# One two-level pipeline loop: four reorderings across TensorE, VectorE and ScalarE in a fused transformer kernel

**Profiler page.** How to read it: one execution, slowest core, us unless ns; L and a number is a source line. 1 busy time by engine, 2 the same in 40 slices (tenths; PEclk the granted TensorE clock), 3 DMA queues, 4 the chain that set the end, 5 groups by cost and what they waited for, 6 DMA issues and landing times.

```text
span 1092.5 us, 19916 instructions
## 1 busy us (share of the span) xinstructions
PE 937.5 (86%) x4896; PEld 709.9 (65%) x4897; DVE 634.6 (58%) x2281; ACT 399.6 (37%) x984; POOL 392.8 (36%) x442
## 2 busy tenths in 40 slices
PE   2689999899999998999999986999999999999600
PEld 1568787687776776777777765666666666666400
DVE  7565564524434335687888886755555555555456
ACT  4133322213222234554657642453333333333200
POOL 6700000000000001165655666565566666665500
PEclk9899989989999999796989995799999999999855
DMA  9200199999999609111111121232222222222297
GB/s 268 61 6 7 32 270 227 226 220 222 219 217 218 135 12 225 50 48 42 56 45 49 55 67 62 78 96 73 76 76 78 78 76 72 80 76 73 76 280 204
DMA packets 110320, 123.68 MB, mean 113 GB/s; under 512 B 11773, under 2 KB 100649, under 8 KB 109675
## 3 DMA queue, kind: packets, MB, share of 16 engines
q1 hardware_dynamic: 92526, 92.88, 37.7%
q0 software_dynamic: 13824, 27.21, 7.6%
q10 hardware_dynamic: 3904, 2.78, 1.0%
HBM read 45.79 MB, written 76.15 MB: 112 GB/s over the span
## 4 chain that ended last, share of the span: by engine, by line
PE 68%; DVE 15%; issue 6%; DMA 5%; ACT 3%; POOL 2%; ACTq 0%; DVEq 0%; SPq 0%; POOLq 0%
PE wide L1338 15%; PE bank L1357 7%; PE wide L1134 7%; PE bank L1152 6%; PE wide L1005 4%; DMA out<-inner 3%; PE wide L1285 3%; PE bank L1347 3%; PE bank L1329 2%; PE bank L1011 2%; PE wide L1263 2%; PE bank L1143 2%; PE bank L1247 2%; PE bank L1055 1%; PE bank L1068 1%
## 5 line engine op out<-in xcount | busy, mean ns | idle before, releaser
L1338 PE MATMUL wide<-early,inner 97*128 (+1 forms) x512 | 193.3, 500 | 5.5 <-issue 5.1
L495 POOL TENSOR_TENSOR inner<-inner 113x384 f32<-113x384 f32 x16 | 16.0, 997 | 405.9 <-DVE inner L1914 405.8
L513 POOL DMA_INDIRECT slots<-rows,slot_s x128 | 125.7, 982 | 66.7 <-issue 34.2
L545 POOL DMA_INDIRECT ycomb<-inner,dest x116 | 116.8, 1007 | 54.4 <-issue 49.4
L1338 PEld LDWEIGHTS wide<-early,inner 97*128 97x128 f32 (+1 forms) x512 | 90.0, 192 | 53.0 <-issue 15.8
L1357 PE MATMUL bank<-early,inner 97*128 (+1 forms) x512 | 108.5, 334 | 0.7 <-DVE inner L2047 0.7
L798 ACT COPY inner<-bank 96x256 f32<-96x256 f32 x128 | 47.1, 368 | 148.8 <-PE bank L1329 148.7
L1134 PE MATMUL wide<-rows,xT 97*113 (+1 forms) x256 | 96.9, 502 | 1.9 <-issue 1.9
L2032 DVE COPY inner<-inner 128x1 f32<-128x1 f32 x116 | 17.9, 154 | 126.4 <-PE wide L1338 95.0
L556 POOL TENSOR_TENSOR inner<-inner 128x192 f32<-128x192 f32 x116 | 67.5, 581 | 64.2 <-ACT inner L805 35.7
L1357 PEld LDWEIGHTS bank<-early,inner 97*128 97x128 f32 (+1 forms) x512 | 80.9, 191 | 5.4 <-issue 2.2
(11 more groups left out here) (306 smaller groups left out, 1870.8 us busy)
## 6 DMA issues: line engine op xcount, KB each, us to landing
slots<-early SPq DMA_DIRECT2D x116, 388.0 KB, 10.9
inner<-slots SPq DMA_DIRECT2D x128, 97.0 KB
inner<-ycomb SPq DMA_DIRECT2D x16, 672.0 KB
early<-in_m SPq DMA_DIRECT2D x1, 4608.0 KB
rows<-in_x SPq DMA_DIRECT2D x4, 864.0 KB, 7.5
rows<-in_f SPq DMA_DIRECT2D x2, 1728.0 KB
out<-inner ACTq DMA_DIRECT2D x16, 168.0 KB
early<-in_m SPq DMA_DIRECT2D x1, 2304.0 KB
```

Of the source, the lines that this page charges most:

```text
L513: G.indirect_dma_start(out=slots_d, out_offset=bass.IndirectOffsetOnAxis(ap=slot_s[:, t, k:k + 1], axis=0), in_=rowbuf[:, slot, k, :], in_ ...
L545: G.indirect_dma_start(out=ycomb_d, out_offset=bass.IndirectOffsetOnAxis(ap=dest[:, slot, :], axis=0), in_=ys[:, slot % 2, :], in_offset=N ...
L1338: ins = pe.matmul(up[slot % 2][:, 0:2 * I1], xTm[0:nrow, slot % 2, k, :], m1[0:nrow, bass.ds(e, 1), k, :], start=(k == 0), stop=(k == 1))
```

**Old kernel.**

| what | value |
|---|---|
| median of 3 runs | 1095.13 us |
| the profiled execution's own time | 1094.75 us, span 1092.5 us |
| granted TensorE clock, mean over the span | 0.913 |
| joint loop: first and last start of `ttt_step` (L1953) | 421.2 and 662.7 us |
| starts of `ttt_step` in the middle of it | 535.03, 550.56, 567.63, 583.66, 599.96, 615.28 us |
| 598 to 614 us: PE, DVE busy, granted clock | 13.45 and 14.11 of 16 us, 1.00 |
| 566 to 582 us: the same | 14.80 and 12.69 of 16 us, 0.89 |
| 500 to 515 us: the same | 15.00 and 9.91 of 15 us, 0.50 |
| 421 to 680 us, TensorE waits for `rt_copy` (L785), for rt_rows (L767), for `ttt_step` (L1953) | 8.7, 7.7 and 3.5 us in total |

**Reference program.**

```python
# L1 attention, 12 heads of 16 channels (a test-time-training layer, one gradient step per image)
Z1 = XK @ W1 + b1
g = ln_fused_l2_bwd(Z1, XV - XK, gamma, beta) * eta / m
W1n, b1n = W1 - XK.T @ g, b1 - g.sum()
out = XQ + ln_fwd(XQ @ W1n + b1n, gamma, beta)
h = h + out @ proj_weight.T + proj_bias
# L1 ffn, 16 experts, 4 of them for each token
t = rmsnorm(layernorm(h)) * scale
vals, idx = top_k(t @ gate_w.T + gate_b, 4)
out = sum over the 4 of softmax(vals) * swiglu(t @ w1[e] + b1[e]) @ w2[e] + b2[e]
```

**Modification.** Four pieces of the joint loop change their place; no arithmetic is changed. TensorE's first product of `ttt_grad` (identity times w1c, into wide[1]) becomes `ttt_base` and is issued ahead of `rt_logits`. VectorE issues `ttt_step` ahead of `rt_place`. ScalarE's `scale_expert` pair goes from ahead of `rt_rows` to behind `ttt_keys`. The block table, three functions behind the step at t = 6, 7 and 8, becomes seven functions at t = 7 to 13, between `rt_spread` and `outer_spread`.

```diff
@@ ScalarE, joint loop
                 ttt_values(t)
                 ttt_keys(t)
+                if 6 <= t < 6 + E1 // 2:
+                    scale_expert(2 * t - 12)
+                    scale_expert(2 * t - 11)
                 if outer:
                     ttt_weights(t - 1)
...
                 if routed:
                     rt_residual(t - 3)
-                if 6 <= t < 6 + E1 // 2:
-                    scale_expert(2 * t - 12)
-                    scale_expert(2 * t - 11)
@@ TensorE
-            def ttt_grad(t):
+            def ttt_base(t):
 
                 when(pe, S["ttt_zh"], t)
                 when(pe, S["ttt_zsq"], t)
                 pe.matmul(wide[1][0:KA, 0, 0:2 * C].rearrange("p (i c) -> p i c", i=2), ident[0:KA, 0:KA],
                           w1c[:, :, :].rearrange("p (a m) c -> p a (m c)", a=1).broadcast_to([KA, 2, C]),
                           start=True, stop=False)
+
+            def ttt_grad(t):
+
                 pe.wait_ge(S["ttt_zz"], t + 1)
                 when(pe, S["rt_tTs"], t - 1)
...
                 after, outer, routed, written = t + 1 < PAIRS, 0 <= t - 1, 0 <= t - 3, 0 <= t - 2
+                if outer:
+                    ttt_base(t - 1)
                 if routed:
                     rt_logits(t - 3)
...
+            ttt_base(PAIRS - 1)
             rt_logits(PAIRS - 3)
             ttt_grad(PAIRS - 1)
@@ VectorE, the table (its 19 instructions are the same, in the same order)
-            def early_table():
...
-            def early_taken():
...
-            def early_rows():
...
+            early_parts = (early_count, early_blocks, early_ends, early_taken, early_expert_of, early_rows, early_list)
@@ VectorE, joint loop
                 if written:
                     ttt_add(t - 2)
                     ready.append(rt_spread(t - 2))
+                if 0 <= t - COUNTED - 4 < len(early_parts):
+                    early_parts[t - COUNTED - 4]()
                 if outer:
                     ready.append(outer_spread(t - 1))
...
                 weighted = ttt_inner(t)
                 if outer:
                     outer_sum(t - 1)
+                ttt_step(t, weighted)
                 if routed:
                     rt_place(t - 3, weighed)
-                ttt_step(t, weighted)
-                if t == COUNTED + 3:
-                    early_table()
-                if t == COUNTED + 4:
-                    early_taken()
-                if t == COUNTED + 5:
-                    early_rows()
```

More of the change, by code:

```diff
@@ L2074, in moe_gate_early, with early_count @@
                                        op0=ALU.add, op1=ALU.mult).then_inc(S["moe_p"], 1)
-            def early_table():
-                count, blocks, ends, ended, one, begins = (per_e[:, q, :] for q in range(6))
+            count, blocks, ends, ended, one, begins = (per_e[:, q, :] for q in range(6))
+            def early_count():
                 V.memset(done[:, 0, E1:E1 + 1], 0.0)
@@ L2081, in early_table, with early_blocks @@
                 link(V.scalar_tensor_tensor(out=count, in0=iota[:, 0:E1], scalar=float(-CAP), in1=base, op0=ALU.mult, op1=ALU.add))
+            def early_blocks():
                 link(V.tensor_copy(per_ei[:, 0, :], count))
@@ L2084, in early_table, with early_ends, early_taken @@
                 link(V.tensor_copy(blocks, per_ei[:, 1, :]))
+            def early_ends():
                 link(V.tensor_tensor_scan(ends, one, blocks, 0.0, ALU.mult, ALU.add))
-            def early_taken():
-                count, blocks, ends, ended, one, begins = (per_e[:, q, :] for q in range(6))
                 link(V.tensor_tensor(begins, ends, blocks, ALU.subtract))
                 link(V.tensor_scalar(begins, begins, -1.0, float(EARLY), ALU.mult, ALU.add))
+            def early_taken():
                 link(V.tensor_scalar(begins, begins, 0.0, None, ALU.max))
@@ L2094, in early_taken, with early_expert_of @@
                 link(V.tensor_tensor(done[:, 1, 0:E1], done[:, 0, 1:E1 + 1], done[:, 0, 0:E1], ALU.subtract))
+            def early_expert_of():
                 link(V.tensor_scalar(ended, ends, iota[:, E1:E1 + 1], None, ALU.is_le))
                 link(V.tensor_reduce(block_f[:, 0:1], ended, AX_X, ALU.add))
+                link(V.tensor_tensor(ended, ended, blocks, ALU.mult))
             def early_rows():
-                count, blocks, ends, ended, one, begins = (per_e[:, q, :] for q in range(6))
-                link(V.tensor_tensor(ended, ended, blocks, ALU.mult))
                 link(V.tensor_reduce(block_f[:, 3:4], ended, AX_X, ALU.add))
@@ L2104, in early_rows, with early_list @@
                 link(V.tensor_scalar(block_f[:, 3:4], block_f[:, 3:4], 128.0, None, ALU.mult))
+            def early_list():
                 link(V.scalar_tensor_tensor(out=block_f[:, 1:2], in0=block_f[:, 0:1], scalar=float(CAP), in1=block_f[:, 3:4],
```

**Outcome.** Change in run time: -0.92%.

| | before | after |
|---|---|---|
| median of 17 runs each, us | 1096.70 | 1086.47 |
| lowest and highest, us | 1092.37 to 1112.63 | 1077.83 to 1094.56 |
| profiled execution, us (span) | 1094.75 (1092.5) | 1086.47 (1084.6) |
| mean granted clock of the profiled execution | 0.913 | 0.914 |
| joint loop, first to last start of the step | 421.19 to 662.73 | 419.68 to 656.11 |

The ratio is 0.9908, 95% interval 0.9889 to 0.9927.

A forecast was written before the change was run, and what follows sets the result against it. TensorE bounds most of the span, a ring from step to step the joint loop's iterations; five losing 0.5 us, eight gaining 0.3 and the table's 3 us make about 3 us less: 1092.3 us, range 1086 to 1098.

The forecast's parts named there:

- The step's gain of 0.3 to 0.5 us an iteration: Joint loop, VectorE: step issued ahead of the place starts about 0.95 us earlier; part given back, leaving 0.3 to 0.5 us.
- GpSimd as the limit: Joint loop at full clock: GpSimd has no slack, its product starting right behind the seventh send; such iterations lose up to 0.6 us.
- the ring through its sends: GpSimd's eight sends begin when the place is done, about 0.6 us later; iteration grows from 15.3 to about 15.9 us.
- The table's 3 us: Joint loop: the moved table no longer delays the mask in three iterations, about 1 us each, 3 us in all.
- The forecast's own rival: GpSimd's ring sets all 13 routed iterations and hides the table's gain: 13 times 0.4 us, about 1100 us; chance of slower 0.18.
- the scaling is worth nearly nothing: Joint loop, ScalarE: moving the scaling gains nearly nothing, as the rows had to wait for VectorE's scales anyway.
- The identity product as a mere helper of the step: TensorE does it in its 0.62 us wait ahead of the logits, so the gradient follows at about 535.0 instead of 535.64.

**Why the prediction was wrong in its size, and right in its direction by luck.**

The forecast was 1092.3 us (1086 to 1098) against 1095.1, 3 us less; measured were 1086.5 against 1096.7, 10 us less. The step that failed: the forecast left TensorE's granted clock out of its sum, and so put it at nothing, and counted the earlier identity product only as room for the step to be of use. The runs showed in its place that this product alone makes the whole gain (ratio 0.9911, against 0.9908 for the whole change), about 6 to 7 of the 10 us by way of the clock, whose median went from 0.908 or 0.909 (two sets of runs) to 0.916. The two terms that made up the forecast's gain, the step and the table, measured nothing. So the direction came out right by luck, and it is luck too that the measured time lies just above the lower end of the range.

- **Main cause: the identity product issued into TensorE's wait ahead of the logits, and with it more of its granted clock.** In each routed iteration TensorE turned the rows, waited 0.62 us for ScalarE's copy of them, and did the logits. The identity product (identity times the weights, which waits for nothing there) now runs in that wait. With this one move alone the kernel took 1086.36 us, ratio 0.9911 (the whole change: 0.9908). That filling the wait is enough, without a shorter way for anything, is shown by the kernel that left the product where it was and issued a second one, for nothing, into the wait: more work, and yet 1085.70 us, ratio 0.9895, its median clock 0.924 where before has 0.908. A granted clock of 0.50 in a stretch is 1.2 GHz, 1.00 is 2.4 GHz. With these two levels the half-clock time of a run is 2 x (1 - mean clock) x time: at the medians 2 x 0.092 x 1097.4 = 202 us before (200 in the other 32 runs), 2 x 0.084 x 1086.5 = 183 us after, 2 x 0.076 x 1085.7 = 165 us with the added product. In the profiled executions most of the difference lies in the loop: from its first step to its last about 63 us at half clock before, 57 after and 28 with the added product.
- **What the move did not do.** It did not take TensorE's idle time away. In the profiled execution of the changed kernel the waits for ScalarE's copy fell from 8.7 us to 0.4, and those for the step rose from 3.5 us to 9.8. From the fourth step to the fifteenth there were five waits for the step of 1.37 to 1.99 us; behind each the second product took 2.27 to 2.75 us (behind two of them the granted clock is 0.50 within 2 us), and in the seven iterations without such a wait 1.48 or 1.49. So the changed kernel still loses its clock, behind other waits than before. Why its mean over many runs is higher all the same is not shown.
- **What the clock is worth.** The runs of one kernel give the price: the changed kernel took 1077.8 us at 0.922 and 1091.6 at 0.910. A straight line through the 128 executions under 1110 us of all kernels run here (one slope for all kernels, one offset each, by least squares) gives 0.36 us for each us at half clock. That is how time and clock go together in these runs; taken as a price, the 17 to 19 us fewer are worth 6.0 to 6.7 us. At equal half-clock time the changed kernel is 3.3 us faster (3.3 plus or minus 1.0), the moved product alone 2.5 (1.2), and the kernel with the added product 2.4 us slower (1.6): it pays for its extra work, and its clock more than pays it back. Of the 3.3 us that the clock does not account for, the traces show one place: iteration 3, where logits and identity product stood between step and gradient, took 16.94 us before and 13.92 us in the changed kernel, both at a clock of 1.00. The one of before came behind an interval at 0.59, so this is a place and not a measured share.
- **What the Trainium skill says of this.** "TensorE: Matmul & The Clock Gate", section "Part 1: The HAM clock gate", says that the half clock is the default and activity releases it; its section "A second HAM failure mode: psum-queue depth-cycling" tells of a kernel whose short idle times between groups of matmuls made the clock go up and down. The runs agree: work added to a 0.6 us wait raised the median of the mean clocks from 0.908 to 0.924.
- **The step's gain of 0.3 to 0.5 us an iteration: wrong.** The forecast had the step, moved ahead of the place, start 0.95 us sooner and the ring gain half of that. The step moved alone gave a ratio of 0.9998 (median 1102.22 us), and added to the product it gave nothing (0.9911 with and without it). In the trace the step does start right behind its inputs, but the place now delays the mask, VectorE's operation on the gradient (2.16 us after the step instead of 1.56; the idle time that was to hide the place was 0.36 us and not about 0.5), and at full clock GpSimd's sends set the iteration in both traces.
- **GpSimd as the limit: right; that the ring through its sends would grow from 15.3 to about 15.9 us: right in some iterations, not in the others.** The place ends 0.6 us later against its inputs: from VectorE's sum, the operation behind GpSimd's first product, to the end of the place it is 4.8 us now and was 4.17. In the iteration from 558.42 to 574.29 us the rest of the ring is nearly as before (1.50 us from the start of GpSimd's product to the sum), and it took 15.87 us, as forecast. In the next one, to 589.62 us, that stretch took 1.05 us instead of 1.50 and the iteration 15.33 us, as 15.32 before. What differs is VectorE's operation on the scales, 113x4 elements: in the longer iteration it was held up until GpSimd's product ended (1.43 us, as at 609.28 us before), in the shorter one it took 0.15 us and was done before that product began. The forecast had no term for this. The kernel with the added product, whose place stayed where it was, took 15.32 to 15.35 us in each of its last five iterations. The Trainium skill, "GPSIMD Engine Reference", section "1. Specifications", says that GpSimd shares its interfaces to SBUF with VectorE, and names VectorE's operations with two inputs in SBUF; the trace agrees, as such an operation took 1.43 us before (609.28 to 610.71) and another one 1.48 us after (553.74 to 555.22), both ending within 0.04 us of GpSimd's product.
- **The table's 3 us: not found.** With scaling and table moved alone the kernel took 1100.34 us, ratio 1.0024 (0.9991 to 1.0057). The forecast's own rival, that the table hides behind GpSimd's ring, would fit, but no run shows that this is the reason. That the scaling is worth nearly nothing was right as far as these runs tell.
- **The identity product as a mere helper of the step: wrong.** The forecast saw the 0.62 us wait, and counted it only as room for the gradient to follow sooner. At full clock that was right: the gradient waits for the step either way, and starts 0.61 us after the step's start before and after. It left out what an idle TensorE does to its own clock, though the page showed a mean of 0.913 and stretches at 0.50.

What stays open: by which waits the half-clock time of the changed kernel became less, since its idle time only moved; whether the added product would do the same in another place, as it also holds the logits back by 0.8 us; why half-clock stretches come in some executions of one program and not in others, and how the 10 us divide exactly between the steady iterations (ratio 0.9953 when only they are changed), iteration 3 and the piece behind the loop.

**What to carry to other kernels.**

Where TensorE is busy for 85 to 90% of the time and its granted clock still falls to half now and then, short waits of TensorE may cost more than their length: look for a product without a pending input that can be issued into them, even where it is off the path at full clock, and look where the idle time comes out instead. Before a stage is costed from one trace, compare the mean clock over many runs; here the part of the gain that goes with it (6 to 7 us) was about twice the rest. And where another engine's ring sets the time of an iteration, moves on the other rings gain nothing until that one is shorter.

**What the runs showed of the hardware that was not expected.**

- 15 products more, whose result nobody reads, made the kernel 11.7 us faster by the medians (1085.70 against 1097.39 us).
- One fall of the clock cost 5.7 to 8.7 us in a single iteration: the same interval took 22.59 us at a mean clock of 0.55, behind two waits of 0.67 and 0.62 us, 16.94 us at 1.00 with the same order, and 13.92 us at 1.00 with the second wait filled and the step moved.
- In the profiled execution of the changed kernel, from the fourth to the fifteenth step, each of the five waits of 1.37 to 1.99 us ahead of the gradient product was followed by a product of 2.27 to 2.75 us; in the seven iterations without such a wait it took 1.48 or 1.49.
- The same program fell into two groups, 1086.6 to 1091.4 us and 1098.2 to 1108.0 us, that differ in the granted clock (0.918 and more, 0.904 and less).
- An operation of VectorE on 113 x 4 elements took 0.15, 0.63 or 1.43 us, by where it fell against GpSimd's product.
